# Mamba loop: four of a pair's sixteen B products made in time-major order by ScalarE and TensorE, eight C products on GpSimd, the logarithm in place

## The edit

Items are taken in another order of states. Of the 16 B products of a pair, the four of the last two states are no longer made by GpSimd: TensorE transposes delta u to time-major order (stages T0 and T1, through mp), where the row of B is a value per partition; ScalarE multiplies by it while it copies to SBUF (prod), and TensorE transposes the products back into a da buffer (fill). For these items the ring slot holds the decay factors and the da buffer the input of the scan, the other way round from the rest. A stage BT turns the rows of B. GpSimd has 12 B products and eight C products where it had 16 and six; VectorE has eight C products where it had ten. In the softplus the subtraction of one comes before the logarithm, which is taken in place in PSUM, relux shares its memory with delta, and the sign is positive throughout. The orders of all engines are written out. The rows of B that are broadcast shrink from eight to six state positions. Lines taken out of the engines' loops are left out below, as are the counters of stages and of semaphores and the parts ahead of the loop, where T0, T1 and BT are also run for the first pair.

```diff
@@ -105,11 +105,12 @@
         uz = sb("uz", [P, 2, 4, N])
         dd = sb("dd", [P, 2, H2, N])
         delta, absx = dd[:, 0], dd[:, 1]
-        relux = sb("relux", [P, H2, N])
-        logx = sb("logx", [P, H2, N])
+        relux = delta
         dup = sb("dup", [P, 2, 2, H2, 2, N])
         bcf = sb("bcf", [32, N])
-        b_dup = sb("b_dup", [P, 2, NSP, N])
+        b_dup = sb("b_dup", [P, 2, NSP - SPI, N])
+        prod = sb("prod", [P, CH, SPI, NG, 2, 64])
+        b_col = sb("b_col", [P, CH, 2, SPI])
         c_dup = X[:].rearrange("p (k t) d -> p k (t d)", k=2).rearrange("p k (s n) -> p k s n", s=NSP)
         states = sb("states", [P, RING, SPI, N])
...
@@ -179,16 +182,25 @@
-        DELTA0, DELTA1, BC, OUT, Z0, Z1, CONV0, CONV1 = range(8)
-        BEFORE = (CONV0, CONV1, DELTA0, DELTA1, BC, Z0, Z1)
...
+        GROUPS_OF = ((4, 6, 0, 2), (6, 4, 0, 2))
+        BY_PE = NSP - SPI
         def item(i):
-            return i // 8, SPI * (i % 8 // 2), i % 2
-        ON_POOL = (1, 4, 6, 7, 11, 14)
+            return i // 8, GROUPS_OF[i // 8][i % 8 // 2], i % 2
+        ON_PE = tuple(i for i in range(ITEMS) if item(i)[1] == BY_PE)
+        ON_POOL = (0, 2, 4, 5, 6, 10, 11, 14)
         POOL_C = len(ON_POOL)
         DVE_C = ITEMS - POOL_C
+        POOL_B = ITEMS - len(ON_PE)
         BUFFER = (0, 1, 2, 0, 1, 2, 0, 2, 0, 2, 0, 1, 2, 0, 1, 2)
         SOFT, SOFT_FIRST, BEFORE_SOFT, AFTER_SOFT = 1, 2, 4, 11
...
@@ -267,6 +311,17 @@
                 elif stage == BC:
                     for c in range(2):
                         last = nc.tensor.matmul(mp[0:32, :], w_bc[:, c, :], u[:, c, :], start=(c == 0), stop=(c == 1))
+                elif stage == BT:
+                    for c in range(CH):
+                        last = nc.tensor.matmul(mp[:, 32 * c:32 * c + 32], bcf[:, c * P:(c + 1) * P], ident[0:32, 0:32],
+                                                start=True, stop=True)
+                elif stage in (T0, T1):
+                    pe.wait_ge(du_ready, m + 1)
+                    for k in range(2):
+                        c = 2 * (stage - T0) + k
+                        for h in range(H2):
+                            last = nc.tensor.transpose(mp[:, (2 * k + h) * P:(2 * k + h + 1) * P],
+                                                       dd[:, 1, h, c * P:(c + 1) * P], ident[:])
                 last.then_inc(mp_ready, 1)
...
             def softplus(m):
-                pe.wait_ge(sp_lost, m + 1)
+                pe.wait_ge(sp_log, m + 1)
                 for h in range(H2):
-                    nc.tensor.matmul(soft(m)[:, h, :], neg_ident[:], logx[:, h, :], start=False, stop=False,
+                    nc.tensor.matmul(soft(m)[:, h, :], neg_ident[:], absx[:, h, :], start=False, stop=False,
                                      skip_group_check=True)
-                    last = nc.tensor.matmul(soft(m)[:, h, :], neg_ident[:], relux[:, h, :], start=False, stop=True,
+                    last = nc.tensor.matmul(soft(m)[:, h, :], ident[:], relux[:, h, :], start=False, stop=True,
                                             skip_group_check=True)
                 last.then_inc(sp_sum, 1)
+            def write_whole(banks):
+                for h in range(H2):
+                    last = nc.tensor.matmul(banks[:, h, :], ident[:], uz[:, 1, 2, :], start=True, stop=True)
+                return last
+            def fill(n, first, i):
+                if i == ON_PE[0]:
+                    pe.wait_ge(mp_free, turned_after(n))
+                j = user_before(i)
+                if j >= 0:
+                    free(pe, n, j)
+                elif not first:
+                    free(pe, n - 1, j + ITEMS)
+                h, _, g = item(i)
+                for s in range(SPI):
+                    for c in range(CH):
+                        last = nc.tensor.transpose(da[:, BUFFER[i], s, c * P:(c + 1) * P],
+                                                   prod[:, c, s, 2 * h + g].rearrange("p k d -> p (k d)"), ident[:])
+                last.then_inc(fill_done, 1)
             def turn(q):
...
             def body(n, par, uses, first, last):
...
+                def ahead(stage):
+                    if not last:
+                        project(stage, n + 1, 1 - par, place(n, stage))
+                def conv_ahead(stage):
+                    if not is_at(n, PAIRS - 2, PAIRS - 1):
+                        project(stage, n + 2, par, place(n, stage))
+                fill(n, first, 2)
+                if not first:
+                    sums(n - 1, 1 - par, 7)
+                fill(n, first, 3)
+                ahead(DELTA0)
+                sums(n, par, 0)
+                ahead(DELTA1)
+                sums(n, par, 1)
+                ahead(BC)
+                if not first:
+                    output(n - 1, 1 - par, place(n, OUT))
+                fill(n, first, 8)
+                ahead(BT)
+                if not last:
+                    softplus(n + 1)
+                fill(n, first, 9)
+                ahead(Z0)
+                sums(n, par, 2)
+                ahead(Z1)
+                sums(n, par, 3)
+                conv_ahead(CONV0)
+                ahead(T0)
+                sums(n, par, 4)
+                ahead(T1)
+                sums(n, par, 5)
+                conv_ahead(CONV1)
+                sums(n, par, 6)
...
             def decays(n, par, uses, first, last, i):
                 h, s0, g = item(i)
-                factors = da[:, BUFFER[i]]
                 if i in (0, 8):
-                    act.wait_ge(dup_in[par][i // 8], 64 * uses + 64)
-                j = user_before(i)
-                if not (first and j < 0):
+                    act.wait_ge(dup_in[par][h], 64 * uses + 64)
+                if on_pe(i):
+                    factors = states[:, i % RING]
+                    if not (first and i < RING):
+                        slot_free(act, n, i)
+                    nc.scalar.activation(first_columns(factors), zeros[:], ACT.Copy)
+                else:
+                    factors = da[:, BUFFER[i]]
+                    j = user_before(i)
                     if i == AFTER_SOFT and not last:
                         act.wait_ge(du_ready, n + 2)
                     elif j >= 0:
-                        free(n, j)
-                    else:
-                        free(n - 1, j + ITEMS)
-                if (first and j < 0) or i == AFTER_SOFT or not on_pool(j % ITEMS):
-                    nc.scalar.activation(first_columns(factors), zeros[:], ACT.Copy)
+                        free(act, n, j)
+                    elif not first:
+                        free(act, n - 1, j + ITEMS)
+                    if (first and j < 0) or i == AFTER_SOFT or on_pe(j % ITEMS) or not on_pool(j % ITEMS):
+                        nc.scalar.activation(first_columns(factors), zeros[:], ACT.Copy)
                 src = dup[:, par, 0, h, g, :].rearrange("p (b t) -> p b t", b=2)
                 for s in range(SPI):
                     col = (2 * h + g) * NSP + s0 + s
...
@@ -414,23 +513,40 @@
                 elif stage == OUT:
                     last = nc.scalar.activation(O[:, bass.ds(2 * m, 2)], mp[:].rearrange("p (b c d) -> p b c d", b=2, d=DM),
                                                 ACT.Copy)
+                elif stage == BT:
+                    last = nc.scalar.activation(b_col[:], mp[:, 0:32 * CH].rearrange("p (c k g s) -> p c k g s", k=2, g=2, s=NSP)
+                                                [:, :, 1, :, BY_PE:NSP], ACT.Copy)
+                elif stage in (T0, T1):
+                    if stage == T0 and not is_at(m, 0):
+                        act.wait_ge(fill_done, len(ON_PE) * m)
+                    for k in range(2):
+                        c = 2 * (stage - T0) + k
+                        for s in range(SPI):
+                            for sh in range(2):
+                                last = nc.scalar.activation(prod[:, c, s, :, sh, :],
+                                                            mp[:, 2 * P * k:2 * P * (k + 1)].rearrange("p (g d) -> p g d", d=64),
+                                                            ACT.Copy, scale=b_col[:, c, sh, s:s + 1])
                 last.then_inc(mp_free, 1)
...
-            def log(m):
-                if not is_at(m, 0):
-                    free(m - 1, BEFORE_SOFT)
+            def one_more(m):
+                if is_at(m, 0):
+                    act.wait_ge(bank_set, 1)
+                else:
+                    free(act, m - 1, BEFORE_SOFT)
                 act.wait_ge(sp_exp, m + 1)
                 nc.scalar.activation(soft(m), absx, ACT.Identity, bias=1.0).then_inc(sp_one, 1)
-                act.wait_ge(sp_one, m + 1)
-                nc.scalar.activation(logx[:], soft(m), ACT.Ln).then_inc(sp_log, 1)
+            def log(m):
+                act.wait_ge(sp_lost, m + 1)
+                nc.scalar.activation(soft(m), soft(m), ACT.Ln).then_inc(sp_log, 1)
             def softplus(m):
```

(204 more changed lines are left out.)

49 lines of the change are left out of this document (29 added, 20 removed).

## What the kernel has to compute

```python
combined = x @ in_proj_w                       # x: layernorm of (32, 256, 128)
u, x_gate = split(combined, 2)                 # 256 channels each
u = silu(depthwise_conv3(u) + conv_b)
x_dbl = u @ x_proj_w
delta, b, c = split(x_dbl, [256, 272])         # 16 states
delta = softplus(delta @ dt_proj_w + dt_proj_b)
a = -exp(A_log)
def step(h, inp):
    u_t, d_t, b_t, c_t = inp
    h = exp(d_t[:, :, None] * a) * h + d_t[:, :, None] * b_t[:, None, :] * u_t[:, :, None]
    return h, einsum('bds,bs->bd', h, c_t)
y = (scan(step) + u * D_param) * silu(x_gate)
return y @ out_proj_w
# then x = x + layernorm(that), and a mixture of 16 experts with its own residual
```

## Baseline

| | before |
|---|---|
| median of 3 runs | 1381.21 us (1379.45 to 1383.23) |
| span of the profiled execution | 1380.2 us |
| TensorE busy (matmuls) | 1083.0 us, 78% |
| VectorE busy | 1097.5 us, 80% |
| ScalarE busy | 878.5 us, 64% |
| GpSimd busy | 964.8 us, 70% |

### Profiler output for the unedited kernel

One profiled execution on the slowest core, in us unless ns is written; L12 is line 12 of the kernel. 1 busy time (PEld: TensorE's weight loads), 2 busy tenths in 40 slices (PEclk: granted clock), 3 DMA queues, 4 the chain that ended last, 5 costly groups with the idle time before them and its releaser, 6 DMA issues. The chain is left out here.

```text
span 1380.2 us, 15355 instructions
## 1 busy us (share of the span) xinstructions
PE 1083.0 (78%) x4128; PEld 501.5 (36%) x4128; DVE 1097.5 (80%) x1431; ACT 878.5 (64%) x1588; POOL 964.8 (70%) x524
## 2 busy tenths in 40 slices
PE   3777877787777877777788776537799889999896
PEld 2322222222222222222222221115556336666696
DVE  6589999999999999999999999978483872222288
ACT  3577576676677576676676576435442785666786
POOL 0199999999999999999999999922100669000076
PEclk9988899989999899989999898777899999999999
DMA  5645726736636637637537539020000000111013
GB/s 161 145 103 122 171 63 137 155 83 130 145 79 144 146 70 152 137 79 152 125 76 167 125 68 225 14 73 1 1 1 0 24 1 24 45 34 34 24 32 93
DMA packets 48490, 122.87 MB, mean 89 GB/s; under 512 B 5824, under 2 KB 20928, under 8 KB 42304
## 3 DMA queue, kind: packets, MB, share of 16 engines
q1 hardware_dynamic: 46864, 121.01, 39.4%
q10 hardware_dynamic: 1584, 1.36, 0.3%
HBM read 83.55 MB, written 5.24 MB: 64 GB/s over the span
## 5 line engine op out<-in xcount | busy, mean ns | idle before, releaser
L556 POOL TENSOR_TENSOR states<-b_dup,dup 128x1024 f32<-128x1024 f32 x256 | 597.5, 2369 | 62.4 <-DMA dup<-dd 60.7
L649 DVE TENSOR_TENSOR_SCAN da<-da,states 128x1024 f32<-128x1024 f32 x160 | 359.5, 2283 | 39.5 <-ACT da L398 39.5
L398 ACT ACTIVATE da<-dup,decay 128x510 f32<-128x510 f32 x512 | 327.2, 672 | 11.1 <-DVE states L649 11.1
L296 PE MATMUL yp<-states,fold 128*64 128x512 f32 x1024 | 276.3, 666 | 15.7 <-DVE states L575 9.7
L535 POOL TENSOR_TENSOR states<-states,X 128x1024 f32<-128x1024 f32 x96 | 226.9, 2364 | 22.3 <-DVE states L649 22.2
L649 DVE TENSOR_TENSOR_SCAN states<-da,states 128x1024 f32<-128x1024 f32 x96 | 218.5, 2276 | 6.7 <-ACT da L398 6.7
L575 DVE TENSOR_TENSOR states<-da,X 128x1024 f32<-128x1024 f32 x160 | 192.2, 1201 | 0.0
L394 ACT ACTIVATE da<-zeros 128x4 f32<-128x4 f32 x177 | 30.6, 173 | 196.9 <-DVE states L575 196.2
L296 PEld LDWEIGHTS yp<-states,fold 128*64 128x64 f32 x1024 | 69.5, 152 | 213.1 <-issue 196.5
L1480 DVE TENSOR_TENSOR hx<-glx,upx 128x512 f32<-128x512 f32 x64 | 41.3, 684 | 126.6 <-ACT glx L1445 118.2
L1669 POOL TENSOR_SCALAR put<-row_t,slot_i,slot_w 128x256 f32<-128x256 f32 x25 | 31.1, 1248 | 144.8 <-PE yss L1551 144.8
(11 more groups left out here) (186 smaller groups left out, 1773.6 us busy)
## 6 DMA issues: line engine op xcount, KB each, us to landing
b_dup<-bc_rows SPq DMA_DIRECT2D x32, 1024.0 KB, 9.5
dup<-dd SPq DMA_DIRECT2D x128, 256.0 KB, 11.0
X<-bc_rows SPq DMA_DIRECT2D x64, 512.0 KB, 11.4
out<-X SPq DMA_DIRECT2D x3, 1024.0 KB, 5.1
wg<-in_wgT SPq DMA_DIRECT2D x16, 128.0 KB, 2.1
wu<-in_wuT SPq DMA_DIRECT2D x16, 128.0 KB, 2.1
wd<-in_wdT SPq DMA_DIRECT2D x16, 128.0 KB, 2.1
bc_rows<-bcf SPq DMA_DIRECT2D x16, 64.0 KB, 1.6
```

What stands on the lines that cost most here:

```text
L296: last = nc.tensor.matmul(yp[64 * i:64 * i + 64, :], fold[:], states[:, (2 * step + i) % RING, s, :], start=False, stop=(q == 3 and s == S ...
L398: ins = nc.scalar.activation(factors[:, s, :].rearrange("p (b t) -> p b t", b=2)[:, :, 1:S], src[:, :, 1:S], ACT.Exp, scale=decay[:, col:c ...
L556: nc.gpsimd.tensor_tensor(states[:, i % RING], b_dup[:, par, s0:s0 + SPI, :], dup[:, par, 1, h, g, :].unsqueeze(1).broadcast_to([P, SPI, N ...
L649: nc.vector.tensor_tensor_scan(to.rearrange("p s t -> p (s t)"), factors.rearrange("p s t -> p (s t)"), ring.rearrange("p s t -> p (s t)") ...
```

## A guess before measuring

GpSimd was taken to bound the loop's pair at about 51.8 us, the floor falling to 47.5 and the pair to about 49.5 with new waits; 1381 - 35 + 5 gave about 1351 us, predicted as 1350, range 1325 to 1380.

## Timing with the edit

New time over old: 0.9745, so faster.

The kernel took 1346.84 us (median of four runs, 1343.1 to 1348.1) beside 1380.45 us before (median of four runs, 1379.45 to 1383.23): a ratio of 0.9745, with a 95% interval of 0.9723 to 0.9768. That is 33.6 us less. The profiled executions stand 38.9 us apart (1380.2 and 1341.3 us), since the profiled one of after is the fastest of its four.

What follows compares the result with a forecast made beforehand.

Steps and rivals of the forecast that it cites:

- the sum: Whole kernel: 1381 - 35 for the loop's pairs + 5 for the later start, about 1351 us.
- GpSimd sets the old pair: Mamba loop before: a pair takes about 51.8 us, set by GpSimd, busy 50.2 to 51.0 us with 22 products.
- 20 were put at 47.4 us: GpSimd in the loop after: 20 products a pair instead of 22 at about 2.37 us each, 47.4 us.
- Both moves are needed: Loop: four B products off GpSimd, two C products from VectorE to it; pair floor from about 51.8 to 47.5 us.
- The old pair was taken as 51.8 us: Mamba loop before: one pair takes about 51.8 us, the length from which the saving is counted.
- New waits of 1.5 to 2 us a pair: Loop after: GpSimd, VectorE and TensorE near the floor, coupled by shared buffers, add these waits; pair about 49.5 us.
- VectorE was taken at 47.6 us: VectorE in the loop after: loses two C products of 1.2 us and comes to about 47.6 us busy.
- TensorE was feared to become the queue: Loop, slower case: TensorE at 46 to 48 us holds up VectorE's scans; pair 52.5 us, kernel about 1397; slower 0.11.
- The softplus only reorders the chain and its links keep their lengths: Softplus in the loop: taking the logarithm in place changes only the chain's order, no link's length.
- Start delayed by 5 us: Ahead of the loop: first transposed B products, sixteen copies and their transposes, delay the start by about 5 us.
- Everything behind the loop stays: Experts and all else behind the loop: no change in time.
- the 35 forecast for 15 pairs: Loop: each pair 2.3 us shorter, at about 49.5 us, times 15 pairs, 35 us saved.

## Looking back

### Why the prediction was right

The forecast was 1350 us with a range of 1325 to 1380; the measured time was 1346.84 us. The main cause of the outcome is the one it named: GpSimd set the pair of the loop, and the change lowers its load below VectorE's while VectorE's own load falls a little too. With TensorE kept busy by useless repeats, the old division of work ran, in the profiled execution, at GpSimd's floor, 51.04 us a pair with GpSimd busy for 399.4 of 400 us; the kernel after runs at 48.74 us a pair with VectorE busy for 48.32 of them. That the total came within 4 us is in part luck: several steps of the sum were off and cancelled, and about 1.4 of the 3.67 us that a pair gained go with TensorE's clock, which the sum left out.

- **GpSimd sets the old pair: held.** With two more C products and no B product taken away, the pair became 55.48 us, all of it GpSimd's, and the kernel 1448.19 us in its one run. The load itself was taken a little too high: 22 products at 2.37 us would be 52.1 us, more than the pair of 51.8, and 20 were put at 47.4 us. The records overlap; with no wait a product follows the last after 2.31 to 2.32 us, and the 20 of the kernel after keep GpSimd busy for 46.6 us. The "GPSIMD Engine Reference" of the Trainium skill (section 3.1) puts a two-input elementwise operation at about half of VectorE's speed there; the trace agrees, with 2.36 us against 1.23 us for the C products. A C product moved costs GpSimd nearly twice what it saves VectorE, and moved alone it lengthened the pair.
- **Both moves are needed: implied by the sum, and true more sharply than thought.** With the four B products moved and the two C products left on VectorE the kernel took 1410.42 us, 28 us above the kernel before. With only one of the two left there it took 1381.34 us, the same as before. Both of these runs have the new softplus and the new orders too; no run has the new orders without the moved B products, so what the orders alone give or cost is not shown.
- **The old pair was taken as 51.8 us: too short.** That is two pairs of three; every third lasts 53.6 us, and the mean is 52.41. The two stretches chosen for the sum had no such pair in them. The mechanism missed is TensorE's clock. TensorE waits for VectorE ahead of the softplus and of the gate and runs at half clock behind it (0.70 granted between 302 and 308 us), and ahead of each third pair the matmuls of the softplus end so late that ScalarE's next factors, and then VectorE, are late too. Keeping TensorE busy removed it in the profiled execution: 51.04 us a pair, although TensorE did some 5 us more of matmuls a pair (four matmuls of about 0.86 us and one projection of 1.9 us). The median fell from 1382.17 to 1366.47 us; but four of its ten executions, at a slightly lower mean clock than the other six (0.926 to 0.933 against 0.939 to 0.944), stayed at 1379 to 1382 us, which is left unexplained. So of the 3.67 us that a pair gained, about 1.4 us (52.41 - 51.04) is what a busy TensorE alone can give in the old kernel, and 2.3 us (51.04 - 48.74) goes with the move of the floor from GpSimd to VectorE. "TensorE: Matmul & The Clock Gate" of the Trainium skill (Part 1) says that the low rate is the default and activity releases it; the trace agrees, with 0.90 where TensorE waits and 0.97 with the repeats.
- **New waits of 1.5 to 2 us a pair: too high.** VectorE was taken at 47.6 us and is at 48.3, since its C product takes 1.23 us where it took 1.20, and one that stands right behind its own scan starts 2.30 to 2.39 us after that scan began, where before, behind another item's scan, it was 2.19 to 2.21. On top of that come only 0.42 us. TensorE was feared to become the queue at 46 to 48 us; its busy time was 42 to 44, with the clock at 0.96 to 1.00 in place of 0.90. The fear was not idle: with one C product more on VectorE, TensorE paused for up to 2.0 us ahead of the softplus and began it at half clock, and 1.1 us of waits came on top of the 1.3 us of work.
- **The softplus only reorders the chain and its links keep their lengths: wrong.** Put alone into the old kernel it cost 24 us (1406.4 against 1382.17 us). ScalarE has to hand over to VectorE and take back between its two steps, and the matmuls behind run longer at half clock: 13.6 us from the first step to the copy of delta, against 10.8. In the kernel after, with the new orders and the full clock, the same stretch takes 8.1 us; which of the two gives how much no run shows.
- **Start delayed by 5 us: it was 10 to 12.** VectorE's first scan begins at 76.0 us instead of 66.05, and the second of its products of delta and u 12.2 us later than before. In the timeline of the kernel after:

```profile
62.07 3.03 ACT L526 ACTIVATE prod<-mp,b_col 128x256 f32<-128x256 f32 x8 [2.51 <-PE mp L323]
...
65.15 0.66 PE L323 MATMUL mp<-ident,dd 128*128 128x128 f32 x4 [3.12 <-ACT prod L526]
65.84 3.03 ACT L526 ACTIVATE prod<-mp,b_col 128x256 f32<-128x256 f32 x8 [0.75 <-PE mp L323]
...
68.93 5.03 PE L297 MATMUL mp<-xhT,w_conv 128*128 128x512 f32 x6 [3.12 <-ACT prod L526]
```

The products of the first pair go through the one mp bank in turn, 3.03 us of copies twice, before the convolution of the next pair may use it. Then the convolution, after 3.12 us of waiting, runs at half clock, 5.03 us in place of 2.74, and ScalarE waits 5.12 us for it.

- **Everything behind the loop stays: nearly.** It took 4.6 us longer in the profiled execution, in the stretches where TensorE's clock was lower than before (0.71 against 0.77 in the 78 us at the routing, 0.93 against 0.96 at the end); its instructions are the same. No run was made on this part, and why the clock was lower there is open.

In sum: 14 pairs at 3.67 us make 51.3 us instead of the 35 forecast for 15 pairs, less 12.2 us up to the second delta u instead of 5, with 4.4 us saved at the end of the loop and 4.6 us lost behind it: 38.9 us between the profiled executions, 33.6 between the medians.

### What to carry to other kernels

When two engines stand within a few per cent of each other, moving work off the first only helps as far as the second lets it: move the two together, and judge by both busy times of one steady pair, not by the load of the engine that is relieved. Measure the length of several consecutive rounds before taking one as the steady one, since a slow round in three is 1% of the loop. An engine that waits is not free where its clock depends on its work: look at the granted clock of the matmuls that others wait for, and try a few repeats ahead of them before building anything, with enough executions to see whether they help in all of them.

### What the runs showed of the hardware that was not expected

Useless matmuls on TensorE, about 5 us a pair, lowered the median of the kernel before by 15.7 us (1366.47 against 1382.17 us beside it), with six of ten executions some 17 us faster and four no faster, and by 21.5 us where the B products alone were moved (1388.9 against 1410.42 us), with all ten executions faster. The softplus matmuls of two records took 1.02 us at full clock and 1.9 us at half. In the kernel before, the loop fell into a pattern of three pairs, 51.80, 51.62 and 53.60 us, that repeated from start to end; in the kernel after, all pairs were equal to 0.01 us. And a VectorE load of 1.3 us cost 2.4 us a pair; with it came a pause of 2.0 us on TensorE and half-clock matmuls of the softplus, for which the copy of delta waited 2.9 us in place of 1.1.
